# Three of eight expert groups return their outputs through DRAM planes instead of one-hot matmuls

## What was changed

The outputs of groups 1, 3 and 5 (`APART`) are no longer transposed and combined. ScalarE copies them to SBUF, and GpSimd scatters each slot's row into a DRAM array of six planes of 1024 rows, one plane per choice of the token (its running count of chosen experts, from a scan). The array is filled with zeros early on; later its planes are read into SBUF, and VectorE adds them to x. The row number stands in the table where the token number stood; the token number is its low bits. The loads of the second mixture's first weights wait for the first residual.

```diff
+APART = (1, 3, 5)
+JOINT = tuple(g for g in range(NG) if g not in APART)
...
+        planes = [work[:, k * T:(k + 1) * T] for k in range(4)] + [
+            ew[:, i, :, :].rearrange("p i f -> p (i f)") for i in range(2)]
...
+        ychoice = nc.dram_tensor("choices", [K0 * T, P], F32, kind="Internal").ap()
...  SyncE, after the k_parts stores
+            sp.wait_ge(e_zero, 1)
+            sp.dma_start(ychoice.rearrange("(p r) d -> p (r d)", p=P).rearrange(
+                "p (r n) -> p r n", n=F1), view(zeros2, (0, K0 * NC * P // F1), (1, F1))
+                ).then_inc(e_zout, 16)
...  SyncE, after the groups' weights
-            sp.wait_ge(e_T, NPAIR * (NG - 1))
+            sp.wait_ge(e_ys, 16 * NPAIR * len(APART))
+            sp.wait_ge(e_T, NPAIR * (joint_before(4) + 1))
+            for k in range(K0):
+                if k == 4:
+                    sp.wait_ge(e_T, NPAIR * (joint_before(6) + 1))
+                sp.dma_start(planes[k].rearrange("p (c d) -> p c d", c=NC),
+                             ychoice[k * T:(k + 1) * T].rearrange("(c p) d -> p c d", p=P)
+                             ).then_inc(e_plane[k // 4], 16)
+            sp.wait_ge(x2_sb, 1)
             for e in range(RING1):
                 if e == 2:
                     sp.wait_ge(e_xgT, NG)
                 expert_weights(e)
...  GpSimd, after the gathers of group g
+                if g - 2 in APART:
+                    n = apart_before(g - 2)
+                    pool.wait_ge(e_zout, 16)
+                    pool.wait_ge(e_yr, n + 1)
+                    for j in range(NPAIR):
+                        pool.indirect_dma_start(
+                            out=ychoice, in_=yr[:, j, :], in_offset=None,
+                            out_offset=bass.IndirectOffsetOnAxis(
+                                ap=slot_row[:, n % 2, j:j + 1], axis=0),
+                            bounds_check=K0 * T - 1, oob_is_err=False).then_inc(e_ys, 16)
...  ScalarE, step of group g
+                if g in APART:
+                    a.wait_ge(e_Y, g + 1)
+                    if apart_before(g):
+                        a.wait_ge(e_ys, 16 * NPAIR * apart_before(g))
+                    a.copy(yr, bank[7][:, :].rearrange("p (j d) -> p j d", j=NPAIR)
+                           ).then_inc(e_yr, 1)
+                    continue
...  TensorE, step of group g
             for g in range(NG):
                 hidden(g)
-                if g >= 1:
+                if g >= 1 and g in JOINT:
                     dispatch_transposes(g, 0)
                 if g + 2 < NG:
                     slot_numbers(g + 2)
                 if g == 0:
                     shared_outputs(1)
-                else:
+                elif g - 1 in JOINT:
                     combine(g - 1)
                 if g + 1 < NG:
                     gathered_transposes(g + 1)
-                if g >= 1:
+                if g >= 1 and g in JOINT:
                     dispatch_transposes(g, 1)
                 hidden_transposes(g)
-                dispatch_transposes(g, 2)
-                dispatch_transposes(g, 3)
+                if g in JOINT:
+                    dispatch_transposes(g, 2)
+                    dispatch_transposes(g, 3)
                 outputs(g)
...  VectorE
+            def choice_rows():
+                chained(v.tensor_tensor_scan(
+                    choice[:, :], view(ones[:, 0:1], (0, NC * E0)),
+                    selb[:, :, :].rearrange("p c e -> p (c e)"), 0.0, ALU.mult, ALU.add))
+                for g in APART:
+                    es = slice(g * GE, g * GE + GE)
+                    v.scalar_tensor_tensor(
+                        out=sparts[:, :, es, 3],
+                        in0=choice[:, :].rearrange("p (c e) -> p c e", c=NC)[:, :, es],
+                        scalar=float(T), in1=view(row_base[:, 0:1], (1, NC), (0, GE)),
+                        op0=ALU.mult, op1=ALU.subtract).then_inc(e_k, 1)
+            def add_planes(ks_):
+                for k in ks_:
+                    if k in (0, 4):
+                        v.wait_ge(e_plane[k // 4], (64, 32)[k // 4])
+                    ins = v.tensor_tensor(out=x[:, :, :], in0=x[:, :, :],
+                                          in1=planes[k].rearrange("p (c d) -> p c d", c=NC),
+                                          op=ALU.add)
+                    chained(ins)
...  VectorE, step of group g
+                if g in APART:
+                    if g + 3 < NG:
+                        dispatch(g + 3, range(4, 8))
+                    continue
                 dispatch_even(g, 2)
+                if g == NG - 1:
+                    add_planes(range(4))
-                v.wait_ge(e_yh, g + 1)
+                v.wait_ge(e_yh, joint_before(g) + 1)
                 v.tensor_tensor(out=yl, in0=bank[7][:, :].rearrange("p (j d) -> p j d", j=NPAIR),
                                 in1=yh.bitcast(F32), op=ALU.subtract).then_inc(e_yl, 1)
...
+            add_planes(range(4, K0))
```

More of the change, by code:

```diff
@@ L39, with joint_before, apart_before @@
 NPAIR = GS // P
+APART = (1, 3, 5)
+JOINT = tuple(g for g in range(NG) if g not in APART)
+def joint_before(g):
+    return sum(i < g for i in JOINT)
+def apart_before(g):
+    return sum(i < g for i in APART)
 NH, HD = 16, 8
@@ L221, in build @@
         token_f = sb("token_f", [P, NPAIR])
+        slot_row = sb("slot_row", [P, 2, NPAIR], U32)
+        row_base_i, row_base = sb("row_base_i", [P, NC], I32), sb("row_base", [P, NC])
+        choice = ra
+        yr = sres[:, :, :].rearrange("p c e -> p (c e)").rearrange("p (j d) -> p j d", j=NPAIR)
+        zeros2 = ew[:, 0, 0, :]
+        planes = [work[:, k * T:(k + 1) * T] for k in range(4)] + [
+            ew[:, i, :, :].rearrange("p i f -> p (i f)") for i in range(2)]
         token_i = sb("token_i", [P, NC, 2], I32)
@@ L321, in build @@
         e_Y, e_yh, e_yl, e_comb = sem("e_Y"), sem("e_yh"), sem("e_yl"), sem("e_comb")
+        e_zero, e_zout, e_k, e_yr, e_ys, e_plane = (
+            sem("e_zero"), sem("e_zout"), sem("e_k"), sem("e_yr"), sem("e_ys"),
+            sems("e_plane", 2))
         z_sb, z_T, x2_sb = sem("z_sb"), sem("z_T"), sem("x2_sb")
@@ L325, in build @@
             sem("q1_ps"), sem("q1_f"), sem("q1_hi"), sem("q1_res"), sem("q1_mid"), sem("q1_lo"))
-        qd_out, qs_in, nm_in = sem("qd_out"), sems("qs_in", NB), sems("nm_in", 2 * NB)
+        qd_out, qs_in, nm_in = sem("qd_out"), sems("qs_in", NB), sems("nm_in", 4)
         a_zero, a_S, a_max, a_nmp, a_nmTp, a_nmT, a_ST, a_exp = (
@@ L474, in maxima_stacked @@
                                  nmT[k % 2][part * 8:(part + 1) * 8, batch(b)]
-                                 ).then_inc(nm_in[k], 16)
+                                 ).then_inc(nm_in[k % 4], 16)
             queries_stacked(0)
@@ L563, in _ @@
             chained(pool.tensor_copy(soff[:, :, :], soff_i[:, :, :]))
+            chained(pool.iota(row_base_i[:, :], pattern=[[K0 * T - P, NC]], base=9 * T,
+                              channel_multiplier=0))
+            pool.tensor_copy(row_base[:, :], row_base_i[:, :])
+            pool.memset(zeros2, 0.0).then_inc(e_zero, 1)
             for part in range(3):
@@ L669, in return_rows @@
                         bounds_check=2 * T - 1, oob_is_err=False).then_inc(y_out[j % 2], 16)
-            pool.wait_ge(e_comb, NG - 1 + NB)
+            pool.wait_ge(e_comb, len(JOINT) - 1 + NB)
             for k in range(2 * NB):
@@ L774, in dispatch_odd @@
             def dispatch_odd(g, j):
-                a.wait_ge(e_T, NPAIR * g + j + 1)
-                if g >= 1:
-                    a.wait_ge(e_comb, g)
+                n = joint_before(g)
+                a.wait_ge(e_T, NPAIR * n + j + 1)
+                if n:
+                    a.wait_ge(e_comb, n)
                 a.copy(PTs[:, j, :], bank[4][:, :].bitcast(BF16)).then_inc(e_PTa, 1)
@@ L802, in _ @@
             for b in range(NB):
-                a.wait_ge(e_comb, NG + b)
+                a.wait_ge(e_comb, len(JOINT) + b)
                 a.copy(xnT[:, batch(b)], bank[b % 2][:, b // 2 * TB:(b // 2 + 1) * TB]
@@ L1027, in _, with outputs_read @@
             gate_ranks(1)
+            def outputs_read(g):
+                if g in APART:
+                    pe.wait_ge(e_yr, apart_before(g) + 1)
+                else:
+                    pe.wait_ge(e_yl, joint_before(g) + 1)
             def onehot(g, c, j):
@@ L1035, in gathered_transposes @@
                 if g >= 2:
-                    pe.wait_ge(e_yl, g - 1)
+                    outputs_read(g - 2)
                 for j in range(NPAIR):
@@ L1041, in combine @@
             def combine(g, b=None):
-                pe.wait_ge(e_PTa, 2 * (g + 1))
-                pe.wait_ge(e_PTv, 2 * (g + 1))
+                n = joint_before(g)
+                pe.wait_ge(e_PTa, 2 * (n + 1))
+                pe.wait_ge(e_PTv, 2 * (n + 1))
                 for i in range(2) if b is None else [b % 2]:
                     for y, ready in ((yh, e_yh), (yl, e_yl)):
```

(40 more changed lines are left out.)

## What the kernel has to compute

```python
scores = softmax(xf @ gate_w.T); _, idx = top_k(scores + gate_b, 6)
weights = take_along_axis(scores, idx, axis=1)
xb = zeros((E, CAP, D)).at[se, pos].set(xf[tok], mode='drop')   # slots of each expert
h  = silu(einsum('ecd,eid->eci', xb, w1)) * einsum('ecd,eid->eci', xb, w3)
yb = einsum('eci,edi->ecd', h, w2)
y  = zeros_like(xf).at[tok].add(yb[se, pos] * wf[:, None])      # back to the tokens
z  = silu(xf @ ws1.T) * (xf @ ws3.T) @ ws2.T                    # shared expert
x  = x + y + z
```

## Baseline

| what | value |
|---|---|
| median of 3 runs | 343.59 us (343.43 to 345.41) |
| profiled execution | 344.28 us, span 342.5 us |
| TensorE busy | 280.5 us (82%) |
| VectorE busy | 227.7 us (66%) |
| ScalarE busy | 165.3 us (48%) |
| GpSimd busy | 157.0 us (46%) |
| chain that ended last | TensorE 54%, VectorE 16%, DMA 7%, GpSimd 6% |

### Profiler output for the unedited kernel

How to read it: one execution, slowest core, us unless ns; L and a number is a source line. 1 busy time by engine, 2 the same in 40 slices (tenths; PEclk the granted TensorE clock), 3 DMA queues, 4 the chain that set the end, 5 groups by cost and what they waited for, 6 DMA issues and landing times.

```text
span 342.5 us, 6090 instructions
## 1 busy us (share of the span) xinstructions
PE 280.5 (82%) x2180; PEld 193.0 (56%) x2180; DVE 227.7 (66%) x578; ACT 165.3 (48%) x319; POOL 157.0 (46%) x182
## 2 busy tenths in 40 slices
PE   1997839789898989988369999999898899688970
PEld 0675415448787778866113545554456575577740
DVE  2567796535756574446488787776467979968774
ACT  1354231212442244432222776678597787456930
POOL 5864475661344228517305333301450289738613
PEclk9999696757999999999755899999999999989995
DMA  6972193286995565140431500005000005100041
GB/s 208 299 267 86 39 198 65 28 42 167 193 170 147 145 139 45 54 131 1 107 64 50 114 13 3 1 3 169 24 14 2 8 25 135 66 0 18 23 131 61
DMA packets 20473, 29.61 MB, mean 86 GB/s; under 512 B 2878, under 2 KB 13039, under 8 KB 20187
## 3 DMA queue, kind: packets, MB, share of 16 engines
q1 hardware_dynamic: 17211, 25.15, 26.0%
q0 software_dynamic: 1920, 2.90, 9.2%
q10 hardware_dynamic: 1312, 1.18, 1.1%
HBM read 22.66 MB, written 7.39 MB: 88 GB/s over the span
## 4 chain that ended last, share of the span: by engine, by line
PE 54%; DVE 16%; issue 8%; DMA 7%; POOL 6%; ACT 6%; POOLq 1%; ACTq 0%; SPq 0%; DVEq 0%
PE bank L891 46%; PE bank L1088 3%; DVE score L1831 3%; POOL dispatched L654 2%; DMA packc<-in_packc 2%; DMA ks<-returned 2%; DMA ew<-normalised,slot_token 1%; DMA big<-q_parts 1%; PE bank L1100 1%; DVE pbuf L1582 1%; ACT ctxT L772 1%; PE bank L1038 1%; POOL ew L599 1%; POOL big L609 1%; DVE xn L1451 1%
## 5 line engine op out<-in xcount | busy, mean ns | idle before, releaser
L891 PE MATMUL bank<-frbuf,splits 128*128 128x512 f32 (+1 forms) x240 | 61.3, 392 | 1.3 <-DVE frbuf L1883 1.0
L599 POOL DMA_INDIRECT ew<-normalised,slot_token x32 | 34.4, 1075 | 47.7 <-DVE slot_token L1602 40.3
L1831 DVE TENSOR_REDUCE score<-bank 128x2 f32<-128x512 f32 x64 | 42.1, 687 | 14.4 <-PE bank L891 13.7
L891 PEld LDWEIGHTS bank<-frbuf,splits 128*128 128x128 f32 x240 | 42.4, 192 | 12.7 <-issue 3.2
L855 ACT ACTIVATE pbuf<-bank 128x512 f32<-128x512 f32 x64 | 37.1, 598 | 15.8 <-PE bank L891 15.4
L1883 DVE TENSOR_TENSOR frbuf<-pbuf,frbuf 128x512 fp32r<-128x512 f32 (+1 forms) x48 | 36.2, 763 | 11.1 <-ACT pbuf L883 10.8
L879 ACT ACTIVATE frbuf<-bank,biases 128x512 fp32r<-128x512 f32 (+1 forms) x48 | 30.6, 638 | 18.3 <-PE bank L891 17.5
L1608 DVE CAST splits<-bank 128x1024 fp32r<-128x1024 bf16 x16 | 19.6, 1222 | 27.4 <-PE bank L891 21.5
L891 PE MATMUL bank<-ks,big 128*128 128x256 bf16 x128 | 29.5, 322 | 6.5 <-DVE score L1831 3.7
L891 PE MATMUL bank<-splits,frbuf 128*128 128x512 f32 (+1 forms) x144 | 32.0, 373 | 0.8 <-ACT frbuf L800 0.8
L883 ACT ACTIVATE pbuf<-bank,biases 128x512 f32<-128x512 f32 (+1 forms) x48 | 30.3, 632 | 0.0
(11 more groups left out here) (223 smaller groups left out, 545.3 us busy)
## 6 DMA issues: line engine op xcount, KB each, us to landing
big<-in_w SPq DMA_DIRECT2D x8, 704.0 KB
ew<-in_ew SPq DMA_DIRECT2D x16, 256.0 KB, 3.7
big<-in_w SPq DMA_DIRECT2D x8, 352.0 KB
ks<-k_parts SPq DMA_DIRECT2D x4, 512.0 KB, 8.6
k_parts<-parts SPq DMA_DIRECT2D x2, 768.0 KB, 3.9
big<-q_parts SPq DMA_DIRECT2D x8, 192.0 KB
returned<-vbuf SPq DMA_DIRECT2D x1, 1024.0 KB, 13.9
dispatched<-vbuf SPq DMA_DIRECT2D x1, 660.0 KB, 9.8
```

What stands on the lines that cost most here:

```text
L599: pool.indirect_dma_start(out=xg[:, g % 2, j, :], out_offset=None, in_=xn_dram, in_offset=bass.IndirectOffsetOnAxis(ap=slot_token[:, g % 3 ...
L891: return pe.matmul(out_, lhsT, rhs, start=start, stop=stop, skip_group_check=True)
L1831: v.tensor_reduce(nm1[:, c, 2 * hp:2 * hp + 2], bank[m % 2][:, :].rearrange("p (h k) -> p h k", h=2), X, ALU.max, negate=True).then_inc(a_ ...
```

## A guess before measuring

The prediction took TensorE to pace the group loop, about 11 us a group; 15 - 10 - 2.7 + 2 - 1.5 gave about 3 us, put at 5 for shorter waits: 338.5 us, range 331 to 346.

## Measured

The kernel now needs 1.8% more time.

The changed kernel took 349.83 us (median of 10 runs, 348.54 to 352.66) against 343.59 us: a ratio of 1.0184, 95% interval 1.015 to 1.0217. The profiled execution took 348.90 us, span 347.1 us, 4.6 us more than that of before.

A forecast was written before the change was run, and what follows sets the result against it.

The forecast's parts named there:

- The loop should have ended 15 us earlier: Loop over the first mixture's eight groups: three scattered groups save 20 us at most, less waits; it ends some 15 us earlier.
- The transposes (1.8 us a group): TensorE in each scattered group: the one-hot transposes fall away, saving some 1.8 us.
- The wait for VectorE's one-hot (1 us a group): TensorE ahead of the slot matmuls: most of the wait for the last one-hot goes, 1 us per scattered group.
- the combine's 3.9 us: TensorE in the group loop: each scattered group loses its combine, saving 3.9 us.
- 4.6 us of landing: Gathers in the group loop: they need 5 us to issue and 4.6 us to land.
- Scatters ahead of gathers: GpSimd in the loop: four scatters a group stand between gathers, a wait of 1 to 2 us per pair of groups.
- The end: Behind the loop: plane loads and four additions give 10 us back, two more additions before the residual about 2.7 us.
- GpSimd's zeroing: After the loop: zeroing that held the next statistics until 158.43 falls into the wait, returning some 2 us.
- The weights of the second mixture: After the first residual: these weights, requested later, meet the query transfers and cost 1 to 2 us more.
- the step from there to 5 us: Whole kernel: the terms sum to about 3 us; since waits may be shorter, the gain was put at 5 us.
- The rival named in the forecast: Zeros, scatters and weights crowd DMA; loop gains 8 us, planes cost 13: about 348 us; chance of over 1% slower 0.18.

## Looking back

### Why the prediction was wrong

The forecast was 338.5 us, 5 us faster; the kernel became 6.2 us slower (349.83 against 343.59 us). The main cause is the way back of the scattered groups' outputs. At the end of the loop VectorE waits for the DRAM planes and adds four of them ahead of the last combine, and TensorE, which stood still meanwhile, runs that combine at a lower clock. The first residual comes 12.5 us behind the last copy of outputs instead of 3.3 us, which is 9.2 us more, while the loop ends only 4.3 us earlier (148.66 instead of 152.93 us). With the plane loads and additions left out, the kernel took 342.45 us.

- **The loop should have ended 15 us earlier, and ended 4.3 us earlier. This is the step that failed.** The sum took 6.7 us from each scattered group (1.8 for its transposes, 3.9 for its combine, 1 for a wait) and gave back 1 to 2 for late gathers. The next four points say what went wrong in it.
- **The transposes (1.8 us a group) were not on the path.** TensorE was busy with them, but beside ScalarE's copies, which the next matmuls need in any case. Without them it waits 0.77 and 0.67 us for the copies; the steps of groups 1 and 3 took 10.82 us instead of 11.01 and 10.96. With the transposes put back the kernel took 348.4 us, no more than without.
- **The wait for VectorE's one-hot (1 us a group) moved and did not go.** It was read from a wait of 0.79 us ahead of the slot matmuls. In steps 2 and 4 that wait vanished (0.80 us before), but in steps 3 and 5 it grew from 0.79 us to 1.35 and 1.37.
- **The combine had hidden late gathers.** The rows of group 3, issued up to 89.97 us, landed at 97.7, and TensorE waited 4.58 us for them. Before, it worked on the combine in that time and took up these rows at 97.91 us without a wait. So the combine's 3.9 us were not saved there, and step 2 took 12.31 us instead of 10.98, because TensorE's work behind the wait ran at a granted clock of 0.58. The forecast used 4.6 us of landing, the median of the whole loop. The issues between 84 and 90 us show another time (count, median us to landing), for the kernel before, the kernel after, and the kernel after with the zero fills of the second mixture moved ahead of the loop:

```profile
ew<-normalised,slot_token POOLq DMA_INDIRECT x4, 8.6
...
ew<-normalised,slot_token POOLq DMA_INDIRECT x4, 8.3
...
ew<-normalised,slot_token POOLq DMA_INDIRECT x4, 4.0
```

  The change did not make these transfers slow: they were as slow before, with a DMA share of 1.05 over 84 to 98 us, and out of sight. The DMA engines were full with a group's weights and the zero fills:

```profile
84.00:98.00 14.00, 7.98 (x95) 6.58 (x94) 6.44 (x15) 2.39 (x5) 9.15 (x9) 0.87 1.04 209
```

  (windows of the kernel after: DMA share 1.04 over 84 to 98 us, while TensorE was busy 7.98 of 14 us). The Trainium skill, page "DMA: Bandwidth & Descriptors", section "Issuing engines are not separate DMA queues", says that transfers started by different engines run on the same 16 DMA engines and interleave. The trace agrees: with the fills moved ahead of the loop the share in the same stretch fell to 0.46, the wait went, and step 2 fell from 12.31 to 6.68 us.
- **Scatters ahead of gathers cost more than 1 to 2 us a pair, but only where something else did not already wait.** GpSimd issues four scatters in 5 us and then four gathers in 5 us. In step 5 this held TensorE (12.94 us instead of 10.97): the first gather of group 6 was issued at 120.59, although its slot numbers were ready at 117.0. The timelines of VectorE and GpSimd after:

```profile
116.87 0.17 DVE L1683 CAST slot_token<-token_f 128x4 uint32<-128x4 f32 x1
...
120.59 0.99 POOL L639 DMA_INDIRECT ew<-normalised,slot_token  x1 [0.30 <-issue]
```

  The rows landed at 129.73 us. TensorE's own wait there is only 0.25 us, because the combine in front ran for 5.51 us instead of 3.88, at a granted clock of 0.70, and covered the rest. With only the fills moved, the same order made step 3 15.24 us long, and the whole kernel took 349.76 us, as before the move. With both the fills moved and the scatters left out, it took 339.52 us, and the last copy came at 143.07. The loop then ended 9.9 us earlier than before. Steps 2, 4 and 6 gave 3.9, 4.3 and 3.3 us, the three combines; the steps of the scattered groups gave nothing (10.85, 11.35 and 11.89 us instead of 11.01, 10.96 and 10.97). So even without both holds the loop did not gain the forecast's 15 us.
- **The end was foreseen and priced too high.** The forecast put 10 us ahead of the low half of the last outputs and 2.7 behind it. The low half came 7.7 us later behind the last copy than before (8.32 against 0.62 us): four additions of 1.25 us each, not 1.4, and 2.7 us of waiting for the planes. The residual came 9.2 us later. The 1.5 us behind the low half are for the most part not the two last additions, which ended 1.12 us before TensorE's part was there. They are the last combine, of which 12 matmuls took 2.93 us at a granted clock of 0.51; 16 of them took 2.33 us before, at 1.00. Doubling all additions gave 356.25 us, 6.4 more, so the first four are on the path; the run with the additions left out and the waits kept (346.73 us, 341.78 to 349.87) was too spread to say it.
- **Small terms.** GpSimd's zeroing, which held the next statistics before, was to return 2 us; GpSimd's part of the statistics began 1.57 us behind the start of the first residual instead of 2.18, so it returned 0.6. The weights of the second mixture were to cost the query transfers 1 to 2 us; the first query load took 5.03 us against 4.83, so they cost 0.2. Their sum with the two large terms, -4.3 + 9.2 - 0.6 + 0.2 = 4.5 us, meets the 4.6 us between the profiled executions. The forecast's own terms gave a gain of 2.8 us; the step from there to 5 us rested on the hope of shorter waits.
- **The rival named in the forecast came near in its figures:** DMA engines crowded, gathers late, a loop that gains 8 us and planes that cost 13, with 348 us. Both sizes were smaller, their difference about right. Its reason was right in part. Gathers were late, but those of step 2 no later than before, and the scatters held the next ones by their place in GpSimd's order. What the 3 MB of zeros for the planes were feared for did not show: the loop's first copy of outputs comes at 79.86 us in both traces. The fill was issued at 27.7 us and landed 11.1 us later, in a stretch where the DMA engines of the kernel before were one to two tenths busy.

Two things stay open. The runs of the changed kernel and of its variants spread over 3 to 9 us, where those of the kernel before spread over 3 to 5; the waits for rows and the clock differ between the profiled executions, but no run isolates it. And leaving out the planes gained 7.4 us by the medians, where the traces put 9.2 us behind the last copy.

### What to carry to other kernels

Taking work from the busiest engine gains only what no other engine's result is waited for at that place: look at what follows the work and when its other inputs arrive, before its time is counted as saved. A combine of 4 us can be what hides a transfer; take the landing time of that very transfer in that stretch, and not the median, when the hiding work goes. Work that is returned behind the loop stands in the way of whatever waits there: here four additions cost their full 5.0 us, while two more lay beside TensorE's last combine. Whether other groups than 1, 3 and 5 would have paid less was not run.

### What the runs showed of the hardware

- After 4.58 us of waiting for rows, TensorE's work ran in part at the lower clock level of 1.2 GHz (granted clock 0.58 of 2.4 GHz over the next 4.2 us), and after the 7.6 us in which it waited for the low half of the last outputs, the last combine ran at 0.51. These stretches are in the windows of the kernel after:

```profile
97.70:101.90 4.20, 4.15 (x34) 3.72 (x34) 0.39 (x1) 2.13 (x3) 3.29 (x4) 0.58 0.56 118
...
157.70:162.80 5.10, 5.07 (x25) 5.07 (x25) 3.66 (x8) 0.75 (x2) 0.04 (x1) 0.51 0.05 5
```

  A wait therefore costs more than its length: eight one-hot transposes took 1.06 us right behind the wait for rows, and 0.61 us in the step of group 4.
- An indirect scatter of 128 rows of 512 B kept GpSimd for 1.0 us and 0.30 us passed to the next, nearly as a gather (0.94 and 0.30); the last scatter landed in 2.23 us when little else moved. Over all gathers the median landing rose from 4.6 us before to 5.6 after.
